# Extra identity products on TensorE around the slot tables, the y stage and the common expert of a fused embedding, attention and expert kernel

## The chip, the cores and the metric

The kernel runs on one core of one Trainium2 chip. The metric is the device time of one execution in microseconds. Three runs of the kernel before took 1539.19, 1540.78 and 1541.07 us; the median is 1540.78 us. TensorE's clock has two levels, 1.2 and 2.4 GHz, and the profile shows as "PEclk" which share of full speed was granted, 0.50 or 1.00, or a mean between them where it changed inside a stretch.

## The reference, cut to what matters

The program embeds 32 samples of 16 image patches and 77 text tokens into 93 rows of 192 numbers each, and then adds to them, one after the other, the results of four blocks, each on a layer norm of the sum so far:

```python
h = concatenate([tok(x), txt(x_txt)])              # 32 x 93 x 192
h = h + L0_attn(layernorm(h))                      # linear attention with random features
h = h + L0_ffn(layernorm(h))                       # 8 experts, two per row, capacity int(1.2 * N / 8)
h = h + L1_attn(layernorm(h))                      # attention in quantised numbers
h = h + L1_ffn(layernorm(h))                       # a common expert and one of 8 others per row

# L0_ffn, for k in the first and the second choice of each row:
pos  = cumsum(onehot(idx[:, k])) - 1               # place of a row in its expert's buffer
buf  = table of the rows in each expert's slots    # rows past the capacity are dropped
ye   = (up(xpad[buf]) * silu(gate(xpad[buf]))) @ W2
out[buf] += weight * ye

# L1_attn begins with
y = layernorm(h) @ fq_weight(w_qkv).T + b_qkv      # then the range of all of y is needed
```

The added products are in none of this: they multiply an identity matrix by itself, and nothing reads the result.

## The kernel before, in words

The kernel is written engine by engine. Each stage is a block in which every engine has its own list of instructions, and semaphores tie the lists together; at the end of a block the engines meet. On each engine the order of the work is the order of the list. A helper, `pipeline`, calls `emit(base, j, has)` once per step, and `has(k)` says that the work that lags k steps behind is due in this step; the first steps are written out and the rest is a hardware loop.

TensorE has a helper `run_up(nc, g, bank, count)` (L86): it multiplies the 128 x 128 identity by itself `count` times, in float32, into a spare bank of PSUM. It waits for nothing. The kernel before calls it in the first steps of the linear attention (L471, 8, 10, 10 and 8 products) and once ahead of the projection after the quantised attention (L1610, `RUN_UP` = 18).

**The slot tables (`moe_top2`).** VectorE finds for every row and choice its expert and its place, and TensorE sums places over rows (L778, L779). Then `one_hots` (L703 on) builds, in four pieces of eight samples, two one-hot tables on VectorE, and counts each piece up in `s_hots`. `token_table` (L718) runs on TensorE: ahead of every eighth sample it waits for the piece, and then adds eight products of one-hots to one PSUM tile (L723). When the last product is done, `s_tab` lets VectorE read the tile (L729) and turn it into the indices `take` and `put`, and GpSimd gathers the rows of an expert's slots from DRAM by `take` (L856), four gathers per expert. There are two tables, one per choice. The first is built in a block of its own; the second at the head of the next block (L887), in which TensorE then goes through 16 experts: transposes of the gathered rows (L897), for four quarters of the hidden layer the up and the gate product (L916, L920), and the down product (L906). ScalarE copies the transposed rows and computes the silu (L933, L944), VectorE multiplies (L964).

**The y stage (`quantised_attention`, L1060 to L1226).** Eight groups of four samples. VectorE adds the second choice's expert rows to `h` (L1191), takes the statistics (L1196) and computes, with a square root on ScalarE (L1120), the normalised rows `xn` (L1217). TensorE, in step j: projections to q and k of group j-1 (L1153, three tiles, twelve instructions), then the transposes of group j (L1161, each sample as soon as VectorE has it), then the projection to v of group j-1 (L1170). ScalarE copies all results out of PSUM, in step j first two of the three q and k tiles of group j-1, then the square root of group j, then the rest, the transposed rows and v. VectorE also takes the maximum and minimum of everything (L1186, L1224) of group j-2. Ahead of the first step TensorE transposes the weights (L1140), waits for ScalarE's copies of them (`s_wcp`), and waits until three small transfers of biases have landed (`s_bias`). SyncE issues these behind the loads of the first two groups' expert rows:

```python
load_results(sp, 0)
load_results(sp, 1)
sp.dma_start(w_qk[KH:KH + 1, 1, :], a["b_qkv"][:, 0:2 * D]).then_inc(s_bias, 16)
sp.dma_start(w_v[KH:KH + 1, 1, :], a["b_qkv"][:, 2 * D:3 * D]).then_inc(s_bias, 16)
sp.dma_start(w_out[KH:KH + 1, 1, :], a["b_proj"][:, :]).then_inc(s_bias, 16)
```

**The common expert (`moe_shared`).** VectorE routes the rows (L1899 on). TensorE waits for the one-hots (`s_hot`), sums them with three small products (L1861 to L1864), waits for the common expert's weights and bias (`s_w`), and then goes through eight groups of four samples: two tiles of the hidden layer at a time (L1874, L1878), ScalarE's gelu between (L1855), and the down product (L1890).

Of the kernel before, what the change touches and what calls it, by code (L numbers as in the profile page):

```python
# [13 lines left out]
F32 = mybir.dt.float32  # L14
# [19 lines left out]
EPS_Q = 1.1920928955078125e-07  # L34
RUN_UP = 18
FIRST_STEPS = (8, 10, 10, 8)
NO_TOKEN = 1000000
QC = 3
QB = H // 4 * QC
# [25 lines left out]
def wait(eng, sem, value):  # L65

    if not isinstance(value, int) or value > 0:
        eng.wait_ge(sem, value)  # L68
# [17 lines left out]
def run_up(nc, g, bank, count):  # L86

    for _ in range(count):
        nc.tensor.matmul(bank[:, 0:128], g.ident[:], g.ident[:], start=True, stop=True)
# [590 lines left out]
def moe_top2(nc, g, a):  # L680
# [4 lines left out]
    E, CAP, SLOT, HID = 8, int(1.2 * B * L / 8), 448, 512  # L685
    TILE, NTL, NF, FIRST = SLOT // 4, 4, HID // 128, 4
    with ExitStack() as ctx:
# [27 lines left out]
                tt(one_a[:, n, E * NTL:], same[:, n], spread(count_b[:, TILE + E * NTL + c:TILE + E * NTL + c + 8], E * NTL),  # L715
                   ALU.mult).then_inc(s_hots, 1)

        def token_table(te, k, table):  # L718

            for s in range(B):  # L720
                if s % 8 == 0:
                    te.wait_ge(s_hots, 4 * k + s // 8 + 1)
                last = nc.tensor.matmul(table, one_i[:, s], one_a[:, s], start=s == 0, stop=s == B - 1)  # L723
            last.then_inc(s_tab, 1)
# [16 lines left out]
        with ExitStack() as ctx2:  # L741
# [10 lines left out]
            tile_of = sb2("tile_of", [L, 2, B])  # L752
            p_pos = ctx2.enter_context(nc.psum_tensor("p_pos", [L, 512], F32))
            p_tab = ctx2.enter_context(nc.psum_tensor("p_tab", [TILE, 512], F32))
            s_c, s_gap, s_e1, s_hotb, s_pos = sem("c"), sem("gap"), sem("e1"), sem("hotb"), sem("pos")
            with nc.Block() as block:
                @block.sync
# [17 lines left out]
                @block.tensor  # L775
                def _(te):
                    te.wait_ge(s_hotb, 1)
                    nc.tensor.matmul(p_pos[:], tri_b[:], hot_b[:], start=True, stop=False)  # L778
                    nc.tensor.matmul(p_pos[:], ones_b[:], before_b[:], start=False, stop=True).then_inc(s_pos, 1)  # L779
                    token_table(te, 0, p_tab[:, 0:2 * E * NTL])  # L780

                @block.vector
                def _(v):
# [57 lines left out]
        with ExitStack() as ctx3:  # L841
            ps = lambda name, shape, dt=F32: ctx3.enter_context(nc.psum_tensor("m_" + name, shape, dt))
            p_x, p_a, p_g, p_y = [ps(k, [128, 2, 512]) for k in ("p_x", "p_a", "p_g", "p_y")]
            table = p_y[0:TILE, 1, 0:2 * E * NTL]
            s_c2, s_back, s_first = sem("c2"), sem("back"), sem("first")
            with nc.Block() as block:
# [37 lines left out]

                @block.tensor
                def _(te):
                    token_table(te, 1, table)  # L887

                    def emit(base, j, has):
                        n = at(base, j)  # L890
                        if has(0):
                            te.wait_ge(s_xin[j % 2], base * 8 * NTL + 16 * NTL * (j // 2 + 1))
                            wait(te, s_xtc, n)
                            for t in range(NTL):
                                slots = slice(t * TILE, t * TILE + TILE)
                                for c in range(2):
                                    last = nc.tensor.transpose(p_x[:, c, slots], xin[:, j % 2, t, 64 * c:64 * c + 128],  # L897
                                                               g.ident[0:TILE, 0:TILE])
                            last.then_inc(s_xt, 1)
                        if has(1):  # L900
                            te.wait_ge(s_idx[1], 1)
                            te.wait_ge(s_hid, at(base, j) * NF)
                            wait(te, s_y, at(base, j - 1))
                            for t in range(NTL):
                                for f in range(NF):
                                    last = nc.tensor.matmul(p_y[0:TILE, t // 2, t % 2 * D:t % 2 * D + D],  # L906
                                                            hid[:, (j - 1) % 2, f, t * TILE:t * TILE + TILE],
                                                            down[:, (j - 1) % E, f], start=f == 0, stop=f == NF - 1)
                            last.then_inc(s_mm2, 1)
                        if has(0):  # L910
                            te.wait_ge(s_xtc, n + 1)
                            te.wait_ge(s_wts[j], 16)
                            for f in range(NF):
                                wait(te, s_hid, n * NF + (f - 1))
                                for c, p in enumerate((p_a, p_g)):
                                    nc.tensor.matmul(p[:, f % 2, 0:SLOT], up[:, j % E, c, f * 128:f * 128 + 128],  # L916
                                                     xt[:, j % 2, c], start=True, stop=False)
                                for c, p in enumerate((p_a, p_g)):
                                    rows = slice(64 - 64 * c, 128 - 64 * c)
                                    last = nc.tensor.matmul(p[:, f % 2, 0:SLOT], up2[rows, j % E, f * 128:f * 128 + 128],  # L920
                                                            xt[rows, j % 2, 1 - c], start=False, stop=True)
                                last.then_inc(s_mm1, 1)
                    pipeline(te, 2 * E, 1, emit, E)
# [80 lines left out]
def quantised_attention(nc, g, a):  # L1004
# [9 lines left out]
    with ExitStack() as ctx:  # L1014
# [33 lines left out]
        with ExitStack() as ctx1:  # L1048
# [8 lines left out]
            def load_results(sp, n):  # L1057
# [5 lines left out]
            s_bias, s_wt, s_wcp = [sem("w_" + k) for k in "bias t cp".split()]  # L1063
            xn, xn_t = sb1("xn", [L, GS, D]), sb1("xn_t", [KH + 1, 2, 2, GS * L])
            p_x, p_qk, p_v = ps1("p_x", [KH, 2, 512]), ps1("p_qk", [128, 3, 512]), ps1("p_v", [KH, 2, 512])
            s_ones, s_xn, s_xt, s_xnt, s_qk, s_qkc, s_v, s_vc, s_r0 = [
                sem("y_" + k) for k in "ones xn xt xnt qk qkc v vc r0".split()]
            s_stat, s_var, s_root, s_ln = [sem("ln_" + k) for k in "stat var root rs".split()]
# [7 lines left out]
            with nc.Block() as block:  # L1076
# [58 lines left out]
                @block.tensor  # L1135
                def _(te):
                    for k in range(RT):
                        for t in range(2):
                            lo = k % 2 * D + t * KH
                            last = nc.tensor.transpose(weight_bank(k)[:, lo:lo + KH], rows[:, k, t * KH:t * KH + KH],  # L1140
                                                       g.ident[0:KH, 0:KH])
                        last.then_inc(s_wt, 1)
                    te.wait_ge(s_wcp, 2 * RT)
                    te.wait_ge(s_bias, 48)

                    def emit(base, j, has):
                        n, m = at(base, j), at(base, j - 1)
                        if has(1):
                            te.wait_ge(s_xnt, m + 1)
                            for t in range(MT):  # L1150
                                wait(te, s_qkc, at(base, j - 2) * CP + (1, 2, CP)[t])
                                for k in range(2):
                                    last = nc.tensor.matmul(p_qk[:, t, 0:GS * L], w_qk[0:KH + k, k, t * 128:t * 128 + 128],  # L1153
                                                            xn_t[0:KH + k, (j - 1) % 2, k], start=k == 0, stop=k == 1)
                                last.then_inc(s_qk, 1)
                        if has(0):
                            wait(te, s_xnt, n)
                            for k in range(GS):
                                te.wait_ge(s_xn, n * GS + (k + 1))
                                for t in range(2):  # L1160
                                    last = nc.tensor.transpose(p_x[:, t, k * L:k * L + L], xn[:, k, t * KH:t * KH + KH],  # L1161
                                                               g.ident[0:L, 0:L])
                                last.then_inc(s_xt, 1)
                        if has(1):
                            for t in range(2):
                                wait(te, s_vc, m * 2 + (t - 1))
                                for s in range(2):
                                    for k in range(2):
                                        r = (2 * t + s) * L
                                        last = nc.tensor.matmul(p_v[0:L, t, s * D:s * D + D],  # L1170
                                                                xn_t[0:KH + k, (j - 1) % 2, k, r:r + L],
                                                                w_v[0:KH + k, k], start=k == 0, stop=k == 1)
                                last.then_inc(s_v, 1)
                    pipeline(te, NG, 1, emit)
# [578 lines left out]
def moe_shared(nc, g, a, out):  # L1753
# [10 lines left out]
    with ExitStack() as ctx:  # L1764
# [24 lines left out]
        with ExitStack() as ctx0:  # L1789
# [24 lines left out]
            with nc.Block() as block:  # L1814
# [42 lines left out]

                @block.tensor
                def _(te):
                    te.wait_ge(s_hot, 1)  # L1860
                    nc.tensor.matmul(p_pos[:, 0:B * R], tri_b[:], hot_b[:], start=True, stop=False)  # L1861
                    nc.tensor.matmul(p_pos[:, 0:B * R], ones_b[:], before_b[:], start=False, stop=True)
# [357 lines left out]
```

## Time and profile before

| | us |
|---|---|
| three runs, median (lowest to highest) | 1540.78 (1539.19 to 1541.07) |
| the profiled execution, its own time | 1542.21 |
| its span in the trace | 1540.4 |
| TensorE matmul busy | 1172.0 (76% of the span) |
| VectorE busy | 844.9 (55%) |
| ScalarE busy | 613.4 (40%) |
| GpSimd busy | 286.2 (19%) |

The mean granted clock of TensorE over the span is 0.803. In the page's 40 slices of 38.5 us the granted clock stands in tenths (9 is 90% or more) like this: `9899999755999999969855555555595599989999`. The slot tables lie in the tenth slice, the y stage in the eighteenth to twentieth, and the common expert begins in the thirty-second.

How to read the rows further down: a timeline row has the start in us from the span's start, the length, the engine, the line, the operation, what it writes and reads, how many instructions were merged into the row (x8), and in brackets how long the engine stood idle before it and what ended that. Matrix products are pipelined and their ends are modelled, so the row behind may begin a little before the one ahead ends. A windows row gives, for one stretch, the busy time of each engine, the granted clock, the share of the DMA engines that was busy, and the rate.

### The profile page before, as it was taken

The numbers are of one execution on the slowest core, as the hardware profiler recorded it, in microseconds if no ns is written. First come the engines' busy times: TensorE is split into PE (matmuls) and PEld (weight loads), VectorE is DVE, ScalarE is ACT, GpSimd is POOL, SyncE is SP. The second block draws the span as 40 slices with busy tenths as digits, with TensorE's granted clock in tenths as the row PEclk, the third lists the DMA queues.
The fourth block names the chain that finished last, engine by engine and source line by source line (L and its number), as shares of the span: only waits on it lengthen the run. The fifth ranks groups of instructions, "written<-read, shape, count | busy, mean of one in ns | idle before, by whom it ended". The sixth has DMA issues, their size and how long they took to land. (4 is left out here: it accounts for less than half of the span.)

```text
span 1540.4 us, 29260 instructions
## 1 busy us (share of the span) xinstructions
PE 1172.0 (76%) x10071; PEld 874.0 (57%) x10102; DVE 844.9 (55%) x2029; ACT 613.4 (40%) x1294; POOL 286.2 (19%) x321
## 2 busy tenths in 40 slices
PE   6599999773999999938733266666562699999997
PEld 5566666572555655536523145554452567778886
DVE  3656766557111232328889799999787611222222
ACT  0133333250222222214355388888485522123332
POOL 0111111003444444210000000000000082024443
PEclk9899999755999999969855555555595599989999
DMA  3230000017111121010011100000000351111110
GB/s 95 109 103 1 0 0 0 2 55 287 30 35 27 47 84 40 13 33 27 4 42 45 36 21 16 19 16 13 1 1 1 144 203 35 33 41 51 53 38 1
DMA packets 51522, 69.35 MB, mean 45 GB/s; under 512 B 11270, under 2 KB 44951, under 8 KB 48692
## 3 DMA queue, kind: packets, MB, share of 16 engines
q1 hardware_dynamic: 37946, 52.56, 10.1%
q0 software_dynamic: 12928, 15.03, 3.8%
q10 hardware_dynamic: 576, 0.82, 0.2%
q8 instruction: 43, 0.70, 0.2%
q14 instruction: 29, 0.24, 0.0%
HBM read 41.93 MB, written 23.28 MB: 42 GB/s over the span
## 5 line engine op out<-in xcount | busy, mean ns | idle before, releaser
L964 DVE TENSOR_TENSOR m_hid<-m_p_a,m_silu 128x448 f32<-128x448 f32 x64 | 40.0, 625 | 213.1 <-ACT m_silu L944 213.1
L1440 PE MATMUL q_p_r<-q_more,q_x_b 128*128 128x512 bf16 x64 | 35.6, 557 | 75.5 <-ACT q_o_all L1411 56.2
L906 PE MATMUL m_p_y<-m_mix,m_hid 128*112 128x192 f32 x512 | 86.8, 328 | 8.0 <-issue 7.5
L2059 ACT ACTIVATE r_hid<-rb_p_h,r_own 128x128 f32<-128x128 f32 x192 | 53.1, 376 | 91.6 <-PE rb_p_h L2034 91.6
L906 PEld LDWEIGHTS m_p_y<-m_mix,m_hid 128*112 128x112 f32 x512 | 82.3, 177 | 11.4 <-issue 11.4
L856 POOL DMA_INDIRECT m_xin<-normal_rows,m_take x64 | 66.1, 1032 | 120.9 <-PE m_p_x L897 79.6
L944 ACT ACTIVATE m_silu<-m_p_g 128x448 f32<-128x448 f32 x64 | 34.9, 545 | 130.5 <-PE m_p_g L920 130.5
L865 POOL DMA_INDIRECT expert_rows<-m_y,m_put x64 | 61.7, 964 | 74.5 <-ACT m_y L938 59.5
L1738 PE MATMUL q_p_s<-q_i_qk 128*128 128x1 bf16 x64 | 12.3, 192 | 82.9 <-DVE q_i_qk L1320 62.4
L2041 PE MATMUL rb_p_y<-r_mix,r_hid 128*128 x384 | 72.3, 339 | 0.0
L2077 DVE TENSOR_TENSOR r_biased<-rb_p_y,r_b_down 128x192 f32<-128x192 f32 x32 | 11.4, 357 | 106.9 <-PE rb_p_y L2041 106.9
L2030 PE MATMUL rb_p_h<-r_xt,r_own 128*128 128x128 f32 x384 | 67.6, 300 | 1.5 <-DVE r_own L2071 1.5
L638 PE MATMUL n_p_x<-ident,n_xn 93*128 93x93 f32 x128 | 34.8, 378 | 42.4 <-DVE n_xn L660 42.4
L920 PE MATMUL m_p_a<-m_xt,m_mix 64*128 64x448 f32 x128 | 65.9, 595 | 0.0
L920 PE MATMUL m_p_g<-m_xt,m_mix 64*128 64x448 f32 x128 | 65.9, 595 | 0.0
L916 PE MATMUL m_p_a<-m_xt,m_mix 128*128 128x448 f32 x128 | 64.8, 588 | 1.0 <-ACT m_xt L933 1.0
L2041 PEld LDWEIGHTS rb_p_y<-r_mix,r_hid 128*128 128x128 f32 x384 | 63.1, 193 | 3.9 <-issue 0.2
L1890 PE MATMUL r_p_c<-r_mix,r_hid 128*93 128x192 f32 x384 | 64.1, 326 | 0.0
L1890 PEld LDWEIGHTS r_p_c<-r_mix,r_hid 128*93 128x93 f32 x384 | 60.7, 160 | 4.8 <-issue 3.7
L1957 DVE TENSOR_TENSOR r_biased<-r_p_c,r_b_com 93x384 f32<-93x384 f32 x16 | 8.9, 553 | 98.0 <-PE r_p_c L1890 98.0
L1738 PEld LDWEIGHTS q_p_s<-q_i_qk 128*128 128x128 bf16 x64 | 7.8, 121 | 92.1 <-DVE q_i_qk L1320 56.7
L1855 ACT ACTIVATE r_hid<-r_p_h,r_mix 128x372 f32<-128x372 f32 x48 | 24.8, 567 | 87.4 <-PE r_p_h L1878 87.4
(416 smaller groups left out, 3085.2 us busy)
## 6 DMA issues: line engine op xcount, KB each, us to landing
r_mix<-in_mix SPq DMA_DIRECT2D x9, 1155.0 KB
m_mix<-in_mix SPq DMA_DIRECT2D x8, 1152.0 KB, 15.6
expert_rows<-a_zero SPq DMA_DIRECT2D x4, 1024.0 KB
q_y_qk<-q_i_qk SPq DMA_DIRECT2D x32, 120.0 KB, 2.0
q_i_qk<-q_y_qk SPq DMA_DIRECT2D x32, 120.0 KB, 2.0
routed_in<-a_blank SPq DMA_DIRECT2D x1, 3104.0 KB
r_xin<-routed_in SPq DMA_DIRECT2D x32, 97.0 KB, 1.9
normal_rows<-m_xn_all SPq DMA_DIRECT2D x8, 279.0 KB
```

The lines of the kernel that those rows point to most:

```text
L856: pool.indirect_dma_start(out=xin[:, n % 2, t], out_offset=None, in_=g.xd[:, :], in_offset=bass.IndirectOffsetOnAxis(ap=take[:, n // E, ti ...
L865: pool.indirect_dma_start(out=g.yt[m // E][:, :], out_offset=bass.IndirectOffsetOnAxis(ap=put[:, m // E, tile:tile + 1], axis=0), in_=y[:, ...
L906: last = nc.tensor.matmul(p_y[0:TILE, t // 2, t % 2 * D:t % 2 * D + D], hid[:, (j - 1) % 2, f, t * TILE:t * TILE + TILE], down[:, (j - 1) ...
L916: nc.tensor.matmul(p[:, f % 2, 0:SLOT], up[:, j % E, c, f * 128:f * 128 + 128], xt[:, j % 2, c], start=True, stop=False)
L920: last = nc.tensor.matmul(p[:, f % 2, 0:SLOT], up2[rows, j % E, f * 128:f * 128 + 128], xt[rows, j % 2, 1 - c], start=False, stop=True)
L944: nc.scalar.activation(silu[:, f % 2], p_g[:, f % 2, 0:SLOT], ACT.Silu).then_inc(s_silu, 1)
L964: nc.vector.tensor_tensor(hid[:, j % 2, f], p_a[:, f % 2, 0:SLOT], silu[:, f % 2], ALU.mult)\
L1440: last = nc.tensor.matmul(p_r[:, lo:hi], x_b[:], qq[:, lo:hi], start=False, stop=True)
L1890: last = nc.tensor.matmul(out, hid[:, (j - 1) % 2, f, r:r + L], down0[:, tile_at(f)], start=f == 0, stop=f == NF - 1)
L2030: nc.tensor.matmul(outs[c], own[:, (j - 1) % 2, f_ * 128:f_ * 128 + 128], xt[:, (j - 1) % 2, c], start=True, stop=False)
L2041: last = nc.tensor.matmul(p_y[:, j % 2, 0:D], hid[:, j % 2, k], down_tile(tile_at(k), e_m), start=k == 0, stop=k == NF - 1)
L2059: nc.scalar.activation(hid[:, (j - 1) % 2, k], p_h[:, (j - 1) % 2, k % 2, k // 2 * BLK:k // 2 * BLK + BLK], ACT.Gelu, bias=own[:, (j - 1) ...
```

## The change

A constant `BETWEEN = 6` is added, and `run_up` is called in four more places:

- in `token_table`, six products ahead of the wait for each of the four pieces, in both tables (48 products); the first table writes them to a new PSUM bank `p_run`, the second to a bank that the up product uses later;
- at the entry of the y stage, 18 products behind the waits for the copied weights and for the biases;
- in the y stage, six products ahead of the transposes of each of the eight groups (48 products), behind the q and k projections of the group before;
- at the entry of the common expert's block, 18 products ahead of the wait for the one-hots.

Nothing is removed or moved, and no wait and no transfer is added.

```diff
+BETWEEN = 6
@@ moe_top2
-        def token_table(te, k, table):
+        def token_table(te, k, table, spare):
             for s in range(B):
                 if s % 8 == 0:
+                    run_up(nc, g, spare, BETWEEN)
                     te.wait_ge(s_hots, 4 * k + s // 8 + 1)
                 last = nc.tensor.matmul(table, one_i[:, s], one_a[:, s], start=s == 0, stop=s == B - 1)
             last.then_inc(s_tab, 1)
@@
             p_tab = ctx2.enter_context(nc.psum_tensor("p_tab", [TILE, 512], F32))
+            p_run = ctx2.enter_context(nc.psum_tensor("p_run", [128, 512], F32))
@@
-                    token_table(te, 0, p_tab[:, 0:2 * E * NTL])
+                    token_table(te, 0, p_tab[:, 0:2 * E * NTL], p_run)
@@
-                    token_table(te, 1, table)
+                    token_table(te, 1, table, p_a[:, 0])
@@ quantised_attention
+            p_run = ps1("p_run", [128, 512])
@@
                     te.wait_ge(s_wcp, 2 * RT)
                     te.wait_ge(s_bias, 48)
+                    run_up(nc, g, p_run, RUN_UP)
@@
                         if has(0):
+                            run_up(nc, g, p_run, BETWEEN)
                             wait(te, s_xnt, n)
                             for k in range(GS):
                                 te.wait_ge(s_xn, n * GS + (k + 1))
@@ moe_shared
                 def _(te):
+                    run_up(nc, g, p_h[:, 0], RUN_UP)
                     te.wait_ge(s_hot, 1)
```

## Rows read from the trace of the kernel before

**Rows 1.** Head of the page: the span.

```profile
span 1540.4 us, 29260 instructions
```

**Rows 2.** Timeline of TensorE, slot tables to second expert (start, length, work, [idle before]).

```profile
360.08 0.96 PE L723 MATMUL p_tab<-m_one_a,m_one_i 93*112 93x64 bf16 x8 [5.22 <-DVE m_one_a L715]
...
366.04 0.95 PE L723 MATMUL p_tab<-m_one_a,m_one_i 93*112 93x64 bf16 x8 [1.03 <-DVE m_one_a L715]
...
378.77 1.76 PE L897 MATMUL m_p_x<-ident,m_xin 112*128 112x112 f32 x8 [1.35 <-DMA m_xin<-normal_rows,m_take]
381.52 1.86 PE L916 MATMUL m_p_a<-m_xt,m_mix 128*128 128x448 f32 x2 [1.00 <-ACT m_xt L933]
...
386.60 1.29 PE L916 MATMUL m_p_a<-m_xt,m_mix 128*128 128x448 f32 x2
...
389.53 1.02 PE L916 MATMUL m_p_a<-m_xt,m_mix 128*128 128x448 f32 x2
...
394.83 0.99 PE L897 MATMUL m_p_x<-ident,m_xin 112*128 112x112 f32 x8
```

**Rows 3.** Timeline of VectorE behind the first table's last piece.

```profile
367.10 0.19 DVE L729 COPY m_empty<-p_tab 112x32 f32<-112x32 f32 x1 [0.98 <-PE p_tab L723]
```

**Rows 4.** Timeline of TensorE in the y stage.

```profile
684.44 1.45 PE L1161 MATMUL q_p_x<-ident,q_xn 93*96 93x93 f32 x8 [10.90 <-DVE q_xn L1217]
686.75 6.10 PE L1153 MATMUL q_p_qk<-q_xn_t,q_w_qk 96*128 96x372 f32 x12 [0.86 <-ACT q_xn_t L1127]
693.54 1.15 PE L1161 MATMUL q_p_x<-ident,q_xn 93*96 93x93 f32 x8 [0.69 <-DVE q_xn L1217]
...
697.14 3.92 PE L1153 MATMUL q_p_qk<-q_xn_t,q_w_qk 96*128 96x372 f32 x12
...
711.48 1.45 PE L1161 MATMUL q_p_x<-ident,q_xn 93*96 93x93 f32 x8 [2.20 <-DVE q_xn L1217]
...
722.68 1.14 PE L1161 MATMUL q_p_x<-ident,q_xn 93*96 93x93 f32 x8 [0.70 <-DVE q_xn L1217]
...
732.40 1.45 PE L1161 MATMUL q_p_x<-ident,q_xn 93*96 93x93 f32 x8 [2.20 <-DVE q_xn L1217]
...
743.39 1.15 PE L1161 MATMUL q_p_x<-ident,q_xn 93*96 93x93 f32 x8 [0.69 <-DVE q_xn L1217]
```

**Rows 5.** Timeline of TensorE at the common expert.

```profile
1223.96 0.45 PE L1861 MATMUL r_p_pos<-r_hot_b,r_tri_b 93*93 93x256 bf16 x1 [8.23 <-DVE r_before_b L1914]
...
1229.07 2.85 PE L1874 MATMUL r_p_h<-r_xt_all,r_mix 128*128 128x372 f32 x4 [4.45 <-DMA r_b_com<-in_b_down]
...
1233.39 1.65 PE L1874 MATMUL r_p_h<-r_xt_all,r_mix 128*128 128x372 f32 x4
```

**Rows 6.** Timeline of TensorE: identity products that the kernel before has.

```profile
75.44 2.50 PE L89 MATMUL a_p_qk<-ident 128*128 128x128 f32 x20 [0.27 <-DVE a_arg L567]
...
1109.91 6.31 PE L89 MATMUL q_p_run<-ident 128*128 128x128 f32 x36 [2.51 <-PEq L1368]
```

**Rows 7.** Windows: length, PE, PEld, DVE, ACT, POOL busy, clock, DMA share, GB/s.

```profile
711.00:713.00 2.00, 1.52 (x9) 1.55 (x10) 2.00 (x5) 0.00 (x0) 0.00 (x0) 0.61 0.17 56
...
751.00:753.00 2.00, 0.00 (x0) 0.00 (x0) 1.86 (x7) 1.34 (x3) 0.00 (x0) 1.00 0.00 0
...
1114.00:1114.50 0.50, 0.50 (x6) 0.50 (x6) 0.43 (x3) 0.00 (x0) 0.00 (x0) 0.78 0.00 0
```

**Rows 8.** Windows, a stretch of transposes and small gate products ahead of the common expert.

```profile
1180.00:1200.00 20.00, 16.55 (x100) 15.02 (x100) 10.38 (x42) 13.31 (x52) 0.00 (x0) 0.50 0.01 1
```

**Rows 9.** Timeline of SyncE's queue at the y stage's entry.

```profile
677.13 0.25 SPq L1089 DMA_DIRECT2D q_w_out<-in_b_proj  x1
```

**Rows 10.** Timeline of VectorE at the y stage's entry.

```profile
677.82 1.40 DVE L1191 SCALAR_TENSOR_TENSOR h<-q_got,w,h 93x192 f32<-93x192 f32 x4 [23.02 <-DMA q_got<-expert_rows]
```

**Rows 11.** Windows at the y stage's entry, the last number in GB/s.

```profile
676.00:680.00 4.00, 0.00 (x0) 0.00 (x0) 2.18 (x8) 0.00 (x0) 0.00 (x0) 0.50 0.21 70
```

**Rows 12.** Section 6 of the page: transfers, KB each, us to landing.

```profile
q_y_qk<-q_i_qk SPq DMA_DIRECT2D x32, 120.0 KB, 2.0
```

## The prediction

> **What bounds the kernel now.** I read the head of the page first: the span is 1540.4 us [rows 1]. The profiled execution's own time is 1542.21 us, 1.81 us more than its span and 1.43 us over the median of the three runs shown, 1540.78 us. The sum below is a difference on this span, and I add it to the median. 0.2% is 3.1 us, about what a measurement of this kernel can tell from no change: below 1537.7 us is faster, above 1543.9 us slower.
>
> The change touches four places, and I read TensorE's timeline at each, with the engine that it waits for. At the slot tables TensorE works 0.96 us on a piece of eight products and then waits 1.03 us for VectorE's next one-hots [rows 2]; the last piece of the first table holds up VectorE, whose copy waits 0.98 us for it [rows 3], and behind that copy stand the gathers that the first expert's transposes wait for (the row at 378.77 in [rows 2]). At the y stage's entry TensorE stands 10.90 us until VectorE has the first group [rows 4]. In the y stage the distance between groups is 9.72 us where the clock is up (722.68 to 732.40), 11.20 and 10.99 us where it fell (711.48 to 722.68, 732.40 to 743.39) [rows 4]: at full clock TensorE waits 2.20 us per group, so VectorE sets the pace, and only at half clock TensorE does. At the common expert TensorE idles 8.23 us ahead of its first product and 4.45 us more for a load [rows 5].
>
> **What one insertion costs.** The program has this helper already, and a product is two matmul instructions (36 for 18 products). At full clock 20 took 2.50 us, 0.125 each [rows 6]. The later batch of 36 took 6.31 us from 1109.91 [rows 6], and the granted clock was 0.78 in the half microsecond from 1114.00 [rows 7], so it rose at about 1114.14 from 1.2 to 2.4 GHz, 4.2 us after the start. The remaining 2.1 us hold 17 instructions at 0.125; the other 19 took 4.2 us, 0.22 each. So six products cost 1.5 us at full clock and 2.6 at half, eighteen at most 7.9.
>
> **First table.** The six ahead of piece one fall into a wait of 5.22 us [rows 2]: nothing. The three other sixes don't fit the 1.03 us at either clock, but a piece that shrinks to about 0.5 us at full clock leaves 1.99 - 0.5 = 1.5, just enough. So the question is when the clock rises. The products are the same as those at 1109.91, so I take 4.2 us after the first piece, 364.3. Piece one ends 361.0, six at half clock 363.7, piece two 364.6, six at full clock 366.1, piece three 366.6, six 368.1, piece four 368.6, where it ended at 366.99 [rows 2]: 1.6 us late, 1.4 with some overlap of successive products. If the clock never rises it is 3 x 2.6 + 4 x 0.96 = 11.7 us after 360.08, 371.8 and 4.8 us late; if it is already up at 360.08 the last piece is 0.4 early. The late piece delays the copy, the indices, the gathers and, one for one, the first expert.
>
> **Second table and the first expert.** With the clock up, six and a piece fit VectorE's 1.99 us, so this table costs nothing more; TensorE still waits for the gathered rows (1.35 us, [rows 2]). What can be gained lies behind it: the eight transposes took 1.76 us, against 0.99 at full clock (394.83), 0.77 saved; the first quarter of the up product took 381.52 to 386.60, 5.08 us, the next 2.93, so 2.15 more if it too ran at full clock [rows 2]. The last piece ended 1.35 us before 378.77 and the first product starts at 381.52 [rows 2]: 4.1 us that hold only waits and the transposes. In the y stage the clock fell after a wait of 2.20 us (0.61 granted between 711 and 713) and outlasted another of the same length (1.00 from 751 to 753) [rows 7]. Here the time without products is longer than both waits. I take the transposes' 0.77 as saved and the first quarter as run at half clock again: tables +1.4 - 0.8 = +0.6 us.
>
> The Trainium skill ("TensorE: Matmul & The Clock Gate", Part 4: PE-mode transpose) says that transposes don't bring the full clock. The trace bears it out where TensorE is busy 16.55 of 20 us with transposes and small products at 0.50 [rows 8]. By the rule the transposes here hold nothing, and the sum stays; by the stretch from 751 alone the clock would last into the first quarter, which is the first rival.
>
> **Entry of the y stage.** The eighteen stand behind the wait for the biases, and six more ahead of group 0: 48 instructions in a row, started from half clock. The last bias transfer was issued at 677.4 [rows 9], behind two loads of 4 x 93 x 192 float32 numbers, 286 KB each. The first had landed when VectorE started at 677.82 [rows 10]; at 70 GB/s [rows 11] the second needs 4.1 us more, so the biases land at about 681.9. At the earliest it is 679.4, by the 2.0 us that small transfers take [rows 12]. Thirty-six instructions take 6.3 us as at 1109.91 and twelve more 1.5: TensorE is free at 689.7, and the transposes of group 0, which VectorE released for 684.44 [rows 4], are 5.3 us late. Nothing covers that. In return they and the first projections run at full clock: 3.92 in place of 6.10 us [rows 4]. From the transposes' start it is then 2.0 us to the projections (2.31 at 684.44, less the 0.30 by which 1.45 goes to 1.15), 3.92 for these and 1.5 for the six products: group 1 begins 7.4 us after group 0, at 697.1, where it was 693.54: +3.6 us. VectorE's next normalisation waits for ScalarE's square root, which is queued behind the copies of these projections, so VectorE is late with it.
>
> **Ahead of each y group.** In groups at VectorE's pace 1.5 us of products fit the 2.20 of waiting: free. In the two early groups with waits of 0.7 us they push 0.8 us past it; the first is in the 7.4, the second is taken up by VectorE's pace behind it. What they give is the clock: no long wait is left, so the two slow groups come down to 9.72: -1.48 and -1.27. The stage: +3.6 - 2.75 = +0.8 us. With the biases at 679.4 it is 2.5 less, -1.7.
>
> **Common expert.** Eighteen products at up to 7.9 us fit 8.23 us [rows 5]: nothing on the path. From their end to 1229.07 only three small products run, over 5 us, so the clock is down again there, and rises as before: 0.
>
> **Sum:** +0.6 + 0.8 + 0 = +1.4 us on 1540.78: 1542.2 us. No DMA and no step of another queue is moved.
>
> **Rivals.** (1) *Faster: the clock is up early and outlasts the gaps.* The first six products raise it before 360.08, so the table is 0.4 early, and it survives to the first quarter and to the common expert: -0.4 - 0.77 - 2.15 there; the common expert's first pair of tiles took 1229.07 to 1233.39, 4.32 us, about half of it, 2.1, saved [rows 5]; the y stage stays +0.8. Together -4.6: 1536.2 us. For it: the stretch from 751. Against: 5 us without work at the common expert, and 2.20 us sufficed at 711. Chance 0.09.
>
> (2) *Slower: the y stage gets nothing back.* The products ahead of the groups don't keep the clock, or the slow groups have another cause: +3.6 stays whole, with +0.6 for the tables: +4.2, 1545.0 us. It decides at the first wait after group 2. Against: both slow groups begin with a fall of the clock. Chance 0.10. The Trainium skill (same page, "Why this matters for your kernels") warns of idle gaps longer than the 2.20 us here; by that rule this stage would not lose its clock, the products would have nothing to recover, and the time would be this rival's. The trace differs: 0.61 granted behind a wait of 2.20 us, so I don't follow it.
>
> (3) *Slower: the clock comes too late.* If it isn't up within some 7 us of the first piece and of the biases, the half-clock price is paid: the table 4.8, TensorE at the y entry free only after 48 x 0.22 = 10.5 us, 2.7 later than above. Group 0 is then 8.0 late, the first projections gain nothing, and the six at 2.6 us overrun the 0.7 us wait by 1.9; less the 2.75: +4.8 + 7.2, some 1552.8 us, and half of that if the clock is only a little late. Against: the same products raised it after 4.2 us. Chance 0.08.
>
> That the change does nothing at all is a rival only for the common expert; where it adds work on the path it shows.
>
> **How the numbers follow.** The forecast and its variants, all within 3.1 us of before, have 0.73. Their low end is an early clock at the table (-0.4 - 0.8) and early biases (-1.7): -2.9, 1537.9; the high end is rival 2. The range 1537.9 to 1545.0 leaves out rivals 1 and 3, 0.17. Faster 0.09, same 0.73, slower 0.18.
>
> **What would show it.** Right: last piece of table 0 one to two us later; clock up in the tables, down again before or in the first quarter, which still takes about 5 us; transposes of group 0 at about 689.7; 1.00 through the y stage and 9.72 us per group; the first common tiles still at half clock. Wrong: the first quarter in under 3 us, group 0 on time (biases early), or falls of the clock between groups.

## The result, and the profile after

The changed kernel takes 1546.95 us (median of 20 executions, 1537.87 to 1553.18) beside 1539.90 us of the kernel before on the same chip (median of 20 too). The ratio is 1.0043, with a 95% interval of 1.0027 to 1.0060: 6.6 us slower by the ratio, and the medians stand 7.05 us apart. One of before's twenty took 5349.55 us, and the other nineteen take 1537.80 to 1543.05 us. The forecast was 1542.2 us, the range 1537.9 to 1545.0; the median lies outside it, on the side that had 0.18.

The 20 executions don't lie around the median. Eight take 1537.87 to 1544.16 us, with a mean of 1541.6, which is 1.7 above before; twelve take 1546.35 to 1553.18, with a mean of 1550.0. The mean granted clock of each execution parts them in the same way: 0.814 to 0.819 in the eight, 0.804 to 0.808 in the twelve. The first profile is of one of the eight (1543.71 us, span 1541.9). So I read there whether the steps of the forecast hold; to see where the other 8 us are took a profile of an execution of the other kind, further down.

The timeline of TensorE in the kernel after, at the two tables and the first expert (start, length, work, [idle before]):

```profile
354.73 2.77 PE L90 MATMUL p_run<-ident 128*128 128x128 f32 x12
360.16 0.60 PE L725 MATMUL p_tab<-m_one_a,m_one_i 93*112 93x64 bf16 x8 [2.66 <-DVE m_one_a L716]
...
365.83 1.58 PE L90 MATMUL p_run<-ident 128*128 128x128 f32 x12
367.25 0.56 PE L725 MATMUL p_tab<-m_one_a,m_one_i 93*112 93x64 bf16 x8
...
379.64 0.99 PE L900 MATMUL m_p_x<-ident,m_xin 112*128 112x112 f32 x8 [1.77 <-DMA m_xin<-normal_rows,m_take]
381.62 1.64 PE L919 MATMUL m_p_a<-m_xt,m_mix 128*128 128x448 f32 x2 [0.99 <-ACT m_xt L936]
...
385.92 1.02 PE L919 MATMUL m_p_a<-m_xt,m_mix 128*128 128x448 f32 x2
```

These answer to [rows 2]. The first six lie in the long wait; the last piece now ends at 367.81 instead of 366.99, 0.8 us late, and VectorE's copy behind it [rows 3] begins at 367.91, also 0.8 late:

```profile
367.91 0.19 DVE L731 COPY m_empty<-p_tab 112x32 f32<-112x32 f32 x1 [1.71 <-PE p_tab L725]
```

The transposes are at full clock (0.99 against 1.76). The first quarter takes 381.62 to 385.92, 4.30 us against 5.08: the clock fell at 381.88 and rose at 385.29.

The same view in the y stage:

```profile
680.76 7.94 PE L90 MATMUL q_p_run<-ident 128*128 128x128 f32 x48 [8.22 <-DMA q_w_out<-in_b_proj]
688.54 0.81 PE L1167 MATMUL q_p_x<-ident,q_xn 93*96 93x93 f32 x8
...
695.41 0.81 PE L1167 MATMUL q_p_x<-ident,q_xn 93*96 93x93 f32 x8
...
713.00 1.14 PE L1167 MATMUL q_p_x<-ident,q_xn 93*96 93x93 f32 x8 [0.71 <-DVE q_xn L1223]
...
722.73 1.14 PE L1167 MATMUL q_p_x<-ident,q_xn 93*96 93x93 f32 x8 [0.86 <-DVE q_xn L1223]
...
732.43 1.15 PE L1167 MATMUL q_p_x<-ident,q_xn 93*96 93x93 f32 x8 [0.85 <-DVE q_xn L1223]
...
742.15 1.14 PE L1167 MATMUL q_p_x<-ident,q_xn 93*96 93x93 f32 x8 [0.86 <-DVE q_xn L1223]
```

Against [rows 4]: group 0 is 4.1 us late (688.54 against 684.44), group 1 1.9 late, and from 713.00 on the groups follow one another at 9.73, 9.70 and 9.72 us, with 0.86 us of waiting instead of 2.20. The window that stands beside the first of [rows 7] shows 1.00:

```profile
711.00:713.00 2.00, 1.29 (x12) 1.13 (x11) 1.86 (x7) 1.39 (x3) 0.00 (x0) 1.00 0.20 70
```

The common expert, same timeline, beside [rows 5]:

```profile
1215.95 6.93 PE L90 MATMUL r_p_h<-ident 128*128 128x128 f32 x36 [0.53 <-PEq L594]
1223.66 0.31 PE L1868 MATMUL r_p_pos<-r_hot_b,r_tri_b 93*93 93x256 bf16 x1 [0.78 <-DVE r_before_b L1921]
...
1229.33 2.85 PE L1881 MATMUL r_p_h<-r_xt_all,r_mix 128*128 128x372 f32 x4 [5.25 <-DMA r_b_com<-in_b_down]
```

The products fit, and the clock that they raised is lost again over 5.25 us of waiting: the first tiles take 2.85 us as before.

Laid against the profile before (an execution of 1542.21 us, itself 2.3 us above its median), this execution is 0.99 us ahead at the end of the 16 experts, 1.24 ahead at the end of the y stage, 0.30 ahead at the common expert's first product and 1.46 behind at the end. Nothing here costs 6.6 us.

### The profile page after: what moved, and what is told of

Its sections match the earlier page's. It is cut to its first block and busy times, and to the rows that moved or that the text cites. A ratio compares the mean times of both kernels' runs of the same rounds, so it can differ in the third digit from the quotient of the medians.

```text
span 1541.9 us, 29818 instructions
## 1 busy us (share of the span) xinstructions
PE 1210.1 (78%) x10365; PEld 904.9 (59%) x10366; DVE 845.0 (55%) x2029; ACT 613.0 (40%) x1294; POOL 285.1 (18%) x321
## 5 line engine op out<-in xcount | busy, mean ns | idle before, releaser
L1445 PE MATMUL q_p_r<-q_more,q_minus_b 128*128 128x512 bf16 x64 | 34.8, 543 | 67.0 <-ACT q_more L1413 67.0
```

## Experiments

Theory A: the price of half clock between the pieces of the tables. Theory B: the y stage's entry, on the path. Theory C came out of the first four runs. Each run has its own executions of the kernel before beside it; ratios are against those. "Ahead" and "behind" are said of a profile against the profile of before, both counted from the span's start; "PEq" in a row is TensorE's own sequencer.

**After once more, and its parts alone (e1 to e4).** No edit in e1. The others leave out parts of the change:

```diff
 e2: only run_up(nc, g, spare, BETWEEN) in token_table
 e3: only the 18 and the six per group in the y stage
 e4: only the 18 at the common expert
```

> The changed kernel once more, for a second profile: its times ran from 1537.87 to 1553.18 us, and the first profile, 1543.71 us, came from the faster half. Theory A (the products between the table pieces are paid at half clock): an execution near 1550 us shows pieces 3.3 us apart in both tables instead of 1.99, and the first expert's transposes some 4 to 8 us later than 378.77. Theory B (the y entry): the tables look as in the first profile and the y stage ends 5 us or more late. If this execution is a fast one again (under 1545 us) it tells nothing of either.

> Only the products between the table pieces are left in. Theory A: most of the loss is here, a median of 1544 to 1549 us with runs spread over 10 us or more. Theory B: within 2 us of before, and no wider spread than its 5 us.

> Only the y stage's products are left in, 18 at its entry and six ahead of each group. Theory A: within 2 us of before, by the profile of the change, where group 0 is 4.1 us late and the stage still ends 1.2 us early. Theory B: 1543 us or more, since group 0 is late in every execution and the clock comes too late in most.

> Only the 18 products at the common expert's entry are left in. Both theories: within 1 us of before; the clock is down again before the first tile at about 1229. If this part costs 2 us or more, both are wrong about it.

Measured: e1 1542.62 us, one of the shorter executions, which tells nothing. e2 **1551.65 us, ratio 1.0072 (1.0049 to 1.0096)**; e3 1540.25, 1.0019 (1.0007 to 1.0032); e4 1539.79, 1.0012 (1.0000 to 1.0024), at the edge of what was expected. So the tables alone cost more than the whole change, and more than theory A expected; B has little left.

But A falls as well, by e2's own profile (1552.04 us). There the stages up to the end of the y stage are 0.39 us *ahead* of before, and of the 9.8 us that it has lost at the end 7.7 lie between the end of the quantised attention's scores (0.37 behind) and the common expert's first product (8.04 behind): in the projection after the quantised attention (L1610 to L1628 in before), which the change doesn't touch. A row of a group of instructions has, behind the bar, the busy time in us and the mean ns of one, and then the idle time ahead of them with what ended most of it. The groups of this stage in before:

```profile
L1628 PE MATMUL q_p_u<-q_w_part,q_o_t 96*93 96x192 bf16 (+1 forms) x192 | 22.1, 251 | 3.9 <-ACT q_o_t L1604 2.6
L1619 PE MATMUL q_p_x<-q_ident_b,q_i_o 93*96 93x93 bf16 x64 | 8.2, 211 | 1.3 <-DVE q_i_o L1659 1.3
```

and in e2:

```profile
L1632 PE MATMUL q_p_u<-q_w_part,q_o_t 96*93 96x192 bf16 (+1 forms) x192 | 35.5, 360 | 0.4 <-ACT q_o_t L1608 0.3
L1623 PE MATMUL q_p_x<-q_ident_b,q_i_o 93*96 93x93 bf16 x64 | 11.3, 278 | 1.7 <-DVE q_i_o L1663 1.6
```

The same 192 products last 35.5 instead of 22.1 us. The windows of TensorE show the clock (length, busy, granted clock, DMA share, GB/s). Before:

```profile
1117.00:1121.00 4.00, 2.99 (x31) 1.00 0.00 0
1121.00:1125.00 4.00, 3.49 (x39) 1.00 0.02 6
```

e2:

```profile
1117.00:1121.00 4.00, 2.69 (x28) 0.97 0.00 0
1121.00:1125.00 4.00, 4.00 (x30) 0.50 0.01 2
...
1145.00:1149.00 4.00, 4.00 (x29) 0.50 0.00 0
```

At 1120.73 the clock falls to 1.2 GHz, 6.8 us after the 18 old products had raised it, and stays there until the stage is over, though TensorE is busy without a gap. The timelines show what came ahead of the fall. In before, the 18 products and first transposes stand as in [rows 6], with

```profile
1117.48 0.63 PE L1619 MATMUL q_p_x<-q_ident_b,q_i_o 93*96 93x93 bf16 x4 [1.26 <-DVE q_i_o L1659]
```

and in e2:

```profile
1110.27 5.99 PE L90 MATMUL q_p_run<-ident 128*128 128x128 f32 x36 [2.51 <-PEq L1372]
1117.85 0.64 PE L1623 MATMUL q_p_x<-q_ident_b,q_i_o 93*96 93x93 bf16 x4 [1.59 <-DVE q_i_o L1663]
```

VectorE releases the first transposes 7.57 and 7.58 us after the products' start. The products took 6.31 us in before and 5.99 here, because the clock rose 3.63 us after their start and not 4.31; so they were over sooner and TensorE stood longer before its thin work began. **Theory C:** the change costs nothing much where it stands; it moves this later stage against the moments at which the clock changes, the old products there are over too soon, and the stage runs at half clock.

**The same places, with that stage's clock held by six more products (e5, e6, e8), and before with four fewer (e7).**

```diff
 e5 = after, e6 = e2, e8 = only the six per y group:
-                    run_up(nc, g, p_run, RUN_UP)
+                    run_up(nc, g, p_run, 24)
                     te.wait_ge(s_w, 1)
 e7 = before:
-                    run_up(nc, g, p_run, RUN_UP)
+                    run_up(nc, g, p_run, 14)
```

> Kernel after with its four places left as they are, and with one change in a stage that the change doesn't touch: 24 instead of 18 of the old 512-column products ahead of the projection after the quantised attention. Theory C (the change moves this stage against the clock's changes, so that in most executions the clock that rose during the old products falls again some 3 us later and stays at 0.50 to the stage's end, for some 8 us): six more products, 1.3 to 2.5 us at most, keep TensorE busy over that point; the executions above 1546 us vanish and the median comes to 1539 to 1543 us. Theory A (half clock between the pieces of the tables) and theory B (the y stage's entry): nothing of theirs is touched, the median stays at about 1547 us or goes up by the added products.

> The additions between the pieces of the tables alone (1551.65 us median so far), and 24 instead of 18 old products ahead of the projection after the quantised attention. Theory C: the 8 us go, the median comes to 1539 to 1543 us. Theory A: it stays at 1550 us or more.

> Kernel before with none of the change in it, and 14 instead of 18 old products ahead of the projection after the quantised attention. Theory C: the clock that the change loses there can be lost without the change: many executions, or all, are some 6 to 9 us longer than before (1545 to 1549 us), with the projection's products at half clock to its end. Theories A and B: at most the four products' own time less, 1538 to 1540 us.

> Only the six additions ahead of each group of the y stage (none in the tables, at the y stage's entry or at the common expert), and 24 old products at the projection. Theory C with the prediction's y groups (1.48 and 1.27 us less in the two groups that ran at half clock, 1 to 2 us for the longer run of old products): 1537 to 1540 us, none above 1544. Without theory C the executions near 1547 us could come back.

(By their rows the old products have 128 columns, not 512, and the clock fell 6.8 us after its rise in e2, not some 3.)

Measured: e5 **1540.42 us, 1.0008 (0.9994 to 1.0021)**, none above 1545.87; e6 **1539.27, 0.9995 (0.9977 to 1.0013)**, from 1551.65; e7 **1551.52, 1.0072 (1.0054 to 1.0089)**, a little more than expected; e8 1540.08, at the upper edge of what was expected, 0.9996 (0.9982 to 1.0011), none above 1543.08. Six more products in an untouched stage take back 5.4 of the change's 6.6 us and all of e2's 11; four fewer give the kernel before the same loss with nothing of the change in it. e7's timeline:

```profile
1110.11 5.45 PE L89 MATMUL q_p_run<-ident 128*128 128x128 f32 x28 [2.51 <-PEq L1368]
1117.68 0.74 PE L1619 MATMUL q_p_x<-q_ident_b,q_i_o 93*96 93x93 bf16 x4 [2.12 <-DVE q_i_o L1659]
```

and its window behind it, at half clock like e2's:

```profile
1121.00:1125.00 4.00, 4.00 (x30) 0.50 0.01 2
```

Theories A and B would have left e5 and e6 where they were and e7 at before's time. Nor do the six help by moving the stage: in e6 the first transposes begin 7.57 us after the products' start, as in before. C stands.

**Only the start moved (e9, e10).** One-column instructions on VectorE at the end of the attention make the whole stage begin later; TensorE's work is untouched.

```diff
                     pipeline(v, B, 6, emit)
+                    for _ in range(4):                     # e10: 11
+                        link(ts(col("t1"), col("xc"), -192.0, None, ALU.mult))
```

> Kernel before with four one-column VectorE instructions (0.19 us apart) appended to the quantised attention, so that the whole projection stage begins some 0.8 us later; TensorE's work is that of before. Theory C as a matter of when the stage begins: the old products begin 0.8 us nearer to the moment at which the clock rises (4.31 us after their start in before, 3.63 us in the tables alone, where the clock was lost again), so they are over sooner, the idle time ahead of the first transposes grows to 1.6 us or more, and the clock falls again: 1546 to 1550 us in most executions. If it isn't the moment of the start: 0.8 us more than before, 1539 to 1542 us.

> The same with eleven such instructions, some 2.1 us later. If any later start loses the clock: 1547 to 1552 us. If what counts is how the start falls against the moments at which the clock changes, and these stay where they are, a start 2.1 us later can miss the early rise and get the clock more than 5 us after its start, as the change's own profile did (6.12 us after it, and kept): 1541 to 1544 us, less than with four instructions though the stage begins later.

Measured: e9 **1547.42 us, 1.0045 (1.0028 to 1.0062)**, 7 us for 0.8 us of work. In its profile the clock rose 3.05 us after the products' start, the idle time ahead of the transposes was 1.86 us, and the clock fell again at 1114.99:

```profile
1105.12 5.71 PE L89 MATMUL q_p_run<-ident 128*128 128x128 f32 x36 [3.37 <-PEq L1368]
1112.69 0.64 PE L1621 MATMUL q_p_x<-q_ident_b,q_i_o 93*96 93x93 bf16 x4 [1.86 <-DVE q_i_o L1661]
```

That execution was 5.6 us ahead of before at the end of the scores, so its profile shows the loss but not a pure shift by 0.8 us; the median does not depend on that: the mean granted clock is 0.790 to 0.796 in ten of e9's eleven executions, and so low in only two of the 95 of before that were timed beside these experiments (1547.30 and 1550.20 us).

e10: 1545.81, 1.0027 (1.0010 to 1.0045), between what its two cases expected: in its profile the clock rose 5.58 us after the start and was kept, but three of its twelve executions take over 1550 us, with a mean granted clock of 0.793 or 0.794. The other nine (0.800 to 0.805) have a median of 1544.51, 4.2 us above before, of which the delay itself is 2.2; in the profile 1.1 more is lost at the common expert, and the rest was not located. So a later start doesn't always lose the clock, and which it does isn't settled by the length of the delay alone.

**What before leaves lying (e11, e12).** At the routed expert's entry the clock falls in before at 1353.15 for 13.66 us, in other profiles for 6.8 or 17.1. e11 keeps the tables' and the groups' six, leaves out both entries, takes 24 at the projection and puts six between the routed expert's first transposes and products; e12 has the last two edits in the kernel before.

```diff
                         if has(1):
+                            if isinstance(n, int) and n == 1:
+                                run_up(nc, g, p_y[:, 1], 6)
                             te.wait_ge(s_xtc, n)
                             te.wait_ge(s_own, n)
```

> The parts that cost nothing by the traces so far (between the tables, ahead of each y group), 24 old products at the projection, and six new ones at the routed expert's entry between its first transposes and first products, where the clock falls in before for 13.66 us. None at the entries of the y stage and the common expert. Theory C (every stage that starts thin at the edge of a fall is worth its half-clock time): 1534 to 1538 us, 2 to 5 us below before. If the six at the routed expert don't hold the clock: 1537 to 1541 us.

> Kernel before, with none of the change, 24 instead of 18 old products at the projection and the six at the routed expert's entry. Theory C: 1536 to 1539 us if the six hold the clock there (half clock from 1353.15 to 1366.81 us in before's profile costs some 3 us against profiles in which it lasts 6.83 us), 1539 to 1541 us if not.

Measured: e11 **1533.23 us, 0.9943 (0.9923 to 0.9964)**, 0.8 us below what was expected; e12 **1535.71, 0.9965 (0.9952 to 0.9979)**, with all nine executions within 2.8 us. Both are faster than either kernel. The intervals of the two overlap, so a gain from the parts of the change that e11 keeps is not shown. The timeline of before there:

```profile
1350.46 0.63 PE L2019 MATMUL rb_p_x<-ident,r_xin 128*128 128x128 f32 x4 [2.18 <-PEq L1814]
1352.54 0.68 PE L2030 MATMUL rb_p_h<-r_xt,r_own 128*128 128x128 f32 x4 [1.45 <-DVE r_own L2071]
1353.16 0.80 PE L2034 MATMUL rb_p_h<-r_xt,r_own 64*128 64x128 f32 x4
```

and of e12:

```profile
1350.51 1.50 PE L89 MATMUL rb_p_y<-ident 128*128 128x128 f32 x12
1352.13 0.68 PE L2032 MATMUL rb_p_h<-r_xt,r_own 128*128 128x128 f32 x4
1352.74 0.49 PE L2036 MATMUL rb_p_h<-r_xt,r_own 64*128 64x128 f32 x4
```

Six products fill the 1.45 us, the next group takes 0.49 instead of 0.80 us, and the clock stays at 1.00 from here on until 1527.19. In all sixteen profiles without these six products it falls at this entry; in e11 and e12 it doesn't. Between the common expert's end and the end of the program e12's profile is 6.1 us shorter than before's.

**Longer executions of the change itself, and before held (e13 to e16).** No edit in e13 to e15; e16 is before with the 24 of e5 alone.

> Kernel after unchanged, one profiled execution. If it falls among its longer executions (1549 us or more): theory C expects the clock lost in the projection after the quantised attention, TensorE fully busy at 0.50 there and about 8 us lost between the end of the quantised attention and the common expert's start, with the tables and the y stage as in the first profile of after. If these places have lost it instead, theory C isn't what the change itself does. An execution below 1545 us tells nothing.

> Kernel after once more, another execution; each theory expects of it what it expects of the run before it.

> Kernel after once more, a third execution; each theory expects of it what it expects of the two before it.

> Kernel before with 24 instead of 18 old products at the projection, nothing else. Theory C: before loses the clock there in hardly any execution, so the six products bring nothing: within 2 us of before (1538 to 1541 us), and the 4.6 us that the same edit gained with the six at the routed expert's entry are the routed expert's.

Measured: 1549.77, 1551.90 and 1537.74 us; e16 1539.48, 1.0001 (0.9990 to 1.0012). Of the change's own executions, e13 and e14 lose 7.7 and 7.9 us between the end of the scores and the common expert, e15 none. (All of e14 is 14.2 us longer than e15: 7.9 lie here, and some 3 more in the routed expert, where the clock is down for 13.65 us in e14 and 6.82 in e15.) e14's group of products there:

```profile
L1634 PE MATMUL q_p_u<-q_w_part,q_o_t 96*93 96x192 bf16 (+1 forms) x192 | 35.8, 362 | 0.4 <-ACT q_o_t L1610 0.3
```

its timeline:

```profile
1110.60 5.73 PE L90 MATMUL q_p_run<-ident 128*128 128x128 f32 x36 [2.51 <-PEq L1374]
1118.18 0.63 PE L1625 MATMUL q_p_x<-q_ident_b,q_i_o 93*96 93x93 bf16 x4 [1.85 <-DVE q_i_o L1665]
```

and e15's timeline:

```profile
1109.73 7.05 PE L90 MATMUL q_p_run<-ident 128*128 128x128 f32 x36 [2.51 <-PEq L1374]
1117.30 0.63 PE L1625 MATMUL q_p_x<-q_ident_b,q_i_o 93*96 93x93 bf16 x4 [0.53 <-DVE q_i_o L1665]
```

The same program, once on either side. And e16 says that before needs no help in this stage, so e12's gain is the routed expert's.

Put side by side, the profiles with 18 products at the projection part like this:

| profile | clock rose after products' start, us | idle ahead of first transposes, us | clock |
|---|---|---|---|
| e9, e14, e13, e2 | 3.05, 3.08, 3.59, 3.63 | 1.86, 1.85, 1.60, 1.59 | lost |
| e3, before | 4.07, 4.31 | 1.38, 1.26 | kept |
| e4, e10, e1, e15, after | 5.46, 5.58, 5.73, 5.85, 6.12 | 0.71, 0.66, 0.58, 0.53, 0.40 | kept |

Both columns sort these eleven. Other numbers of products tell them apart: e11, with 24, saw the clock after 3.24 us and kept it, with 0.43 us of idle time; e7, with 14, saw it after 4.37 us and lost it behind 2.12. So it is the idle time that goes with the loss, and an early rise matters because it ends the products sooner.

## Why the prediction was wrong

**The step that failed** is the end of the sum: "+0.6 + 0.8 + 0 = +1.4 us on 1540.78: 1542.2 us. No DMA and no step of another queue is moved." It stopped at the four touched places and let every stage behind them keep its time. A stage 350 us further on did not: the projection, whose clock the change lost in its longer executions, lost 7.7 and 7.9 us in e13 and e14, and holding it took the change from 1.0043 to 1.0008. No rival had such a place, and the range ended at 1545.0 because it was made of touched places alone. The row was in hand: [rows 6] and the window from 1114.00 in [rows 7] are this very stage. I read from them what a product costs, and not that 18 products ended 1.26 us ahead of the first transposes, and what it would cost if they ended sooner.

The same reading went wrong in "I take 4.2 us after the first piece": the moment at which the clock rises is not a property of the products. The same 18 saw it after 3.05 to 6.12 us. (The 4.2 is itself 4.3: 0.78 over half a microsecond puts the rise at 1114.22. Little hangs on that.)

*Point by point, from the profile of after:*

- **One insertion**, 1.5 us at full and 2.6 at half clock: 1.50 and 2.77 us. The 48 at the y stage's entry took 7.94 us, forecast 7.8. Right.
- **First table**, +1.4 us: +0.8. The clock rose at 357.99 already, fell at 361.40 and rose again at 364.81. That the second rise is near the forecast's 364.3 is luck: the forecast had a single rise, counted from the first piece, though the first six products begin 5.4 us ahead of it. Right in kind, too large.
- **Second table and first expert**: nothing more in the table, the transposes 0.77 saved, the first quarter at half clock again. It fell there as forecast, but rose inside it, so 0.8 us came back that the sum didn't have. At the experts' end the execution is 0.99 us ahead; e4, which has none of this, is 1.28 ahead at the same place, so that difference is within what executions vary, and +0.6 is neither shown nor refuted.
- **Entry of the y stage**: biases landed at 680.76 (forecast 681.9), group 0 4.1 us late (5.3). Right in mechanism; group 1, forecast 3.6 late, was 1.9, as the biases landed 1.1 us earlier than the sum took and group 1 followed after 6.87 us instead of 7.4.
- **Ahead of each group**: the clock is 1.00 from 685.67 to 764.17, and the two slow groups came down to 9.73 and 9.72. Right, and rival 2 is out. The six alone (e8) have the stage 2.15 us shorter, where 2.75 was forecast; its median shows no gain; in its profile only 0.6 us of the lead are left at the end of the scores.
- **Common expert**, 0: the products are hidden and the first tiles at half clock as forecast. The clock falls at 1228.39, inside the wait, and rises again at 1235.21, where it rose at 1233.69 in before. Over this stage after's profile loses 1.2 us against before's and e4's 0.8, but e10's, which has no such products, 1.1. So a cost is not told from what executions vary; by its runs e4 is 1.0012 (1.0000 to 1.0024).
- **Rival 1** did not come, nor **rival 3**. The 1552.8 us of rival 3 lies among the longer executions by luck: in e14 (1551.90) the clock is up at the tables and at the y stage's entry as in the first profile of after, and the y stage ends 0.3 us ahead of before.

By the touched places the forecast was near: after with the projection held is 1.0008, some 1.2 us, and the eight shorter executions lie 1.7 us above before, where the sum said 1.4. The interval of the first reaches from 0.9994 to 1.0021, so the sum itself is not confirmed to better than 2 us.

What stays open: why the tables alone lose the projection's clock in nearly every execution, the y stage's part (e3) seldom (three of twelve, by what follows), and the whole change in over half. That it hangs on when the stage begins is shown by e9; what sets the moment of the rise, and so which start loses, can't be told from these profiles. The longer executions of e3 and e2 were not all profiled, but the mean granted clock of each is on record: 0.799 or 0.800 in e3's three above 1544 us against 0.808 to 0.810 in its other nine, 0.796 to 0.798 in five of e2's six against 0.808. A drop of 0.010 over 1547 us is, by an estimate, some 31 us more at half clock, about as long as the projection's 34 us at 0.50 in e2. A mean doesn't say where the clock was lost, so that it was there in these too is likely and not shown.

## What to carry to other kernels

Work added to keep the clock up must be costed at every later stage that starts from half clock, not only where it is put: find the stages whose run-up ends short of their first real work, and see what a half-clock stage there would cost. A stage that is held by a run-up with no margin is a debt that any change upstream can call in; six products of 1.5 us at full clock, put into the idle time itself, removed it (e5) and at the routed expert's entry paid 5 us (e12). When executions fall into groups, profile one of each group before looking for the cause.

## What the runs showed of the hardware

- Behind its first few us the projection stage can run to its end at either clock. With the clock up TensorE is busy 3.49 of 4 us in the projection and keeps 1.00; with it down it is busy 4.00 of 4 and stays at 0.50 to the stage's end, over 30 us in e2. Being fully busy with these small bfloat16 products and transposes didn't bring the clock back, where identity products in float32 brought it within 3.05 to 6.12 us.
- The clock was lost there behind idle times of 1.59 to 2.12 us and thin work, and kept behind 0 to 1.38 us. The Trainium skill ("TensorE: Matmul & The Clock Gate", "Why this matters for your kernels") warns only of idle gaps longer than these; the measured falls decide here.
- One program: 1537.74 to 1553.18 us, and of the 14.2 us between e14 and e15 more than half is one stage's clock. An edit of 0.8 us on VectorE moved the median by 7 us.
